# The last layer of a graph network spread over four steps with six input slots, and five matrix products of zeros per step

### What is the reference?

```python
def _layernorm(x, axis=-1, eps=1e-05):
    m = jnp.mean(x, axis=axis, keepdims=True)
    v = jnp.var(x, axis=axis, keepdims=True)
    return (x - m) / jnp.sqrt(v + eps)
...
    def _L3_gnn_ref(x, src, dst, W):
...
        h_in = x
        agg = jax.ops.segment_sum(x[src], dst, num_segments=N_NODES)
        h = agg @ W.T
        h = jax.nn.relu(h)
        h = h + h_in
        return h
    edge_index = jnp.stack([src, dst])
    x = _layernorm(x + _L0_gnn_ref(x, edge_weight, src, dst, ...
    x = _layernorm(x + _L1_gnn_ref(x, edge_index, edge_weight1, ...
    x = _layernorm(x + _L2_gnn_ref(x, edge_index, edge_weight1, ...
    x = _layernorm(x + _L3_gnn_ref(x, src, dst, L3_gnn_W), axis=-1)
    return x
```

### What does the change do?

The layer's tiles are spread over four steps. In step c TensorE centers tile c-2, multiplies tile c-1 by the weights, then runs five 128x512 products of a tile of zeros into a PSUM bank that nothing reads, and then transposes tile c; the products are left out where there is no tile c or no tile c-1. ScalarE and VectorE are ordered to match, and the normalization is of tile c-3. The inputs get six slots instead of two, the output rows three instead of two, and the scatter on GpSimd is that of tile c-5 instead of c-2. `psY`, `psE` and `reluT` are doubled. VectorE writes the tile of zeros once at the start, and TensorE waits for it. What is computed for each tile stays.

```diff
--- before.py
+++ after.py
@@ -1584,36 +1584,39 @@
         sb = lambda name, shape, dt=F32: ctx.enter_context(nc.sbuf_tensor("f_" + name, shape, dt))
         bank = lambda name: ctx.enter_context(nc.psum_tensor("f_" + name, [P, TILE], F32))
         table = io["x3"]
-        xs, x3r = sb("xs", [P, 2, TILE]), sb("x3r", [P, 2, TILE])
-        cont = sb("cont", [P, 2, TILE], U8)
-        red, reluT = sb("red", [P, 2, TILE]), sb("reluT", [P, TILE])
+        in_slots, out_slots, out_lag = 6, 3, 5
+        xs, x3r = sb("xs", [P, in_slots, TILE]), sb("x3r", [P, in_slots, TILE])
+        cont = sb("cont", [P, in_slots, TILE], U8)
+        red, reluT = sb("red", [P, 2, TILE]), sb("reluT", [P, 2, TILE])
         pre, sq = sb("pre", [P, 2, TILE]), sb("sq", [P, TILE])
         var, lnv, rstd = sb("var", [P, 4]), sb("lnv", [P, 4]), sb("rstd", [P, 4])
-        xo = sb("xo", [P, 2, TILE])
-        psT = [bank(f"psT{k}") for k in range(2)]
-        psY, psE = bank("psY"), bank("psE")
-        src_landed, x3_landed, cont_landed, scattered = [[sem(f"{n}{s}") for s in range(2)] for n in (
-            "src_landed", "x3_landed", "cont_landed", "scattered")]
+        xo = sb("xo", [P, out_slots, TILE])
+        psT, psY, psE = ([bank(f"{n}{k}") for k in range(2)] for n in ("psT", "psY", "psE"))
+        idle, ps_idle, idle_products = sb("idle", [P, TILE]), bank("ps_idle"), 5
+        src_landed, x3_landed, cont_landed = [[sem(f"{n}{s}") for s in range(in_slots)] for n in (
+            "src_landed", "x3_landed", "cont_landed")]
+        scattered = [sem(f"scattered{s}") for s in range(out_slots)]
         (turned, red_ready, y_ready, relu_ready, e_ready, pre_ready, sq_ready, var_ready,
          lnv_ready, rstd_ready, out_ready) = map(sem, (
              "turned", "red_ready", "y_ready", "relu_ready", "e_ready", "pre_ready",
              "sq_ready", "var_ready", "lnv_ready", "rstd_ready", "out_ready"))
+        idle_zero = sem("idle_zero")
         block = ctx.enter_context(nc.Block())
 
         @block.gpsimd
         def _(pool):
             def step(t):
-                now, old = t.tile(0), t.tile(2)
+                now, old = t.tile(0), t.tile(out_lag)
                 if now:
-                    s = now.slot
-                    wait(pool, src_landed[s], 64 * now.half)
-                    wait(pool, turned, now.n - 1)
+                    s = now.at(in_slots)
+                    wait(pool, src_landed[s], 64 * now.turn(in_slots))
+                    wait(pool, turned, now.n - in_slots + 1)
                     for j in range(4):
                         pool.indirect_dma_start(out=quarters(xs[:, s, :])[j], out_offset=None, in_=table,
                                                 in_offset=edge_index(h.src_row, now.n, j)).then_inc(src_landed[s], 16)
                 if old:
-                    s = old.slot
-                    wait(pool, scattered[s], 64 * old.half)
+                    s = old.at(out_slots)
+                    wait(pool, scattered[s], 64 * old.turn(out_slots))
                     pool.wait_ge(out_ready, old.n + 1)
                     for j in range(4):
                         pool.indirect_dma_start(out=io["out"], out_offset=edge_index(h.end_i, old.n, j),
@@ -1621,99 +1624,115 @@
                                                 in_offset=None, bounds_check=NODE_ROWS - 1,
                                                 oob_is_err=False).then_inc(scattered[s], 16)
 
-            run_pool_steps(2, step)
-            for s in range(2):
-                pool.wait_ge(scattered[s], 64 * tiles_in_slot(s))
+            run_pool_steps(out_lag, step)
+            for s in range(out_slots):
+                pool.wait_ge(scattered[s], 64 * tiles_in_slot(s, out_slots))
 
         @block.sync
         def _(sp):
             def step(t):
                 now = t.tile(0)
-                wait(sp, pre_ready, now.n - 1)
-                sp.dma_start(by_row(x3r[:, now.slot, :]), edge_rows(table, now.n)).then_inc(x3_landed[now.slot], 16)
-                wait(sp, red_ready, now.n - 1)
-                sp.dma_start(cont[:, now.slot, :], h.cont_flat[:, bass.ds(now.n * TILE, TILE)].to_broadcast([P, TILE])
-                             ).then_inc(cont_landed[now.slot], 16)
+                s = now.at(in_slots)
+                wait(sp, pre_ready, now.n - in_slots + 1)
+                sp.dma_start(by_row(x3r[:, s, :]), edge_rows(table, now.n)).then_inc(x3_landed[s], 16)
+                wait(sp, red_ready, now.n - in_slots + 1)
+                sp.dma_start(cont[:, s, :], h.cont_flat[:, bass.ds(now.n * TILE, TILE)].to_broadcast([P, TILE])
+                             ).then_inc(cont_landed[s], 16)
 
             run_steps(sp, 0, step)
 
         @block.tensor
         def _(pe):
+            pe.wait_ge(idle_zero, 1)
+
             def step(t):
-                now, last = t.tile(0), t.tile(1)
+                now, last, old = t.tile(0), t.tile(1), t.tile(2)
+                if old:
+                    pe.wait_ge(relu_ready, old.n + 1)
+                    wait(pe, pre_ready, old.n - 1)
+                    for o, x in zip(quarters(psE[old.slot]), quarters(reluT[:, old.slot, :])):
+                        ins = nc.tensor.matmul(o, x, h.w["center"][:, :], start=True, stop=True)
+                    ins.then_inc(e_ready, 1)
+                if last:
+                    pe.wait_ge(red_ready, last.n + 1)
+                    wait(pe, relu_ready, last.n - 1)
+                    nc.tensor.matmul(psY[last.slot][:, :], h.w["w3t"][:, :], red[:, last.slot, :],
+                                     start=True, stop=True).then_inc(y_ready, 1)
+                if now and last:
+
+                    for _ in range(idle_products):
+                        nc.tensor.matmul(ps_idle[:, :], h.w["ident"][:, :], idle[:, :], start=True, stop=True)
                 if now:
-                    s = now.slot
-                    pe.wait_ge(src_landed[s], 64 * (now.half + 1))
+                    s = now.at(in_slots)
+                    pe.wait_ge(src_landed[s], 64 * (now.turn(in_slots) + 1))
                     wait(pe, red_ready, now.n - 1)
-                    for o, x in zip(quarters(psT[s]), quarters(xs[:, s, :])):
+                    for o, x in zip(quarters(psT[now.slot]), quarters(xs[:, s, :])):
                         ins = nc.tensor.transpose(o, x, h.w["ident"][:, :])
                     ins.then_inc(turned, 1)
-                    pe.wait_ge(red_ready, now.n + 1)
-                    wait(pe, relu_ready, now.n)
-                    nc.tensor.matmul(psY[:, :], h.w["w3t"][:, :], red[:, s, :], start=True, stop=True).then_inc(y_ready, 1)
-                    pe.wait_ge(relu_ready, now.n + 1)
-                    wait(pe, pre_ready, now.n)
-                    for o, x in zip(quarters(psE), quarters(reluT)):
-                        ins = nc.tensor.matmul(o, x, h.w["center"][:, :], start=True, stop=True)
-                    ins.then_inc(e_ready, 1)
-
-            run_steps(pe, 0, step)
+
+            run_steps(pe, 2, step)
 
         @block.scalar
         def _(act):
             nc.scalar.preload_act_table_set(LN_EXP)
 
             def step(t):
...
+                last, old, oldest = t.tile(1), t.tile(2), t.tile(3)
                 if last:
...
+                    act.wait_ge(y_ready, last.n + 1)
+                    wait(act, e_ready, last.n - 1)
+                    nc.scalar.activation(reluT[:, last.slot, :], psY[last.slot][:, :], ACT.Relu).then_inc(relu_ready, 1)
+                if oldest:
+                    act.wait_ge(var_ready, oldest.n + 1)
+                    wait(act, rstd_ready, oldest.n)
                     nc.scalar.activation(lnv[:, :], var[:, :], ACT.Ln, bias=h.eps[:, :],
                                          scale=1.0 / P).then_inc(lnv_ready, 1)
...
+                    act.wait_ge(lnv_ready, oldest.n + 1)
+                    wait(act, out_ready, oldest.n)
                     nc.scalar.activation(rstd[:, :], lnv[:, :], ACT.Exp, scale=-0.5).then_inc(rstd_ready, 1)
...
+                if old:
+                    act.wait_ge(pre_ready, old.n + 1)
+                    wait(act, var_ready, old.n)
+                    nc.scalar.activation(sq[:, :], pre[:, old.slot, :], ACT.Square).then_inc(sq_ready, 1)
+
+            run_steps(act, 3, step)
 
         @block.vector
         def _(dve):
+            nc.vector.memset(idle[:, :], 0.0).then_inc(idle_zero, 1)
+
             def step(t):
...
+                now, old, oldest = t.tile(0), t.tile(2), t.tile(3)
+                if oldest:
+                    dve.wait_ge(sq_ready, oldest.n + 1)
+                    wait(dve, rstd_ready, oldest.n)
                     nc.vector.tensor_reduce(var[:, :], by_row(sq[:, :]), AX_X, ALU.add).then_inc(var_ready, 1)
+                if old:
+                    s = old.at(in_slots)
+                    dve.wait_ge(e_ready, old.n + 1)
+                    dve.wait_ge(x3_landed[s], 16 * (old.turn(in_slots) + 1))
```

(44 more changed lines are left out.)

### What did one profiled run look like?

The page is one execution under the profiler, slowest core; times in us unless marked ns, Lnnn a source line. Parts: engine busy times, 40 slices in busy tenths (PEclk is TensorE's granted clock), DMA queues, the critical chain, the costliest instruction groups (busy, mean ns, idle before and its releaser), DMA issues. The chain is left out here.

```text
span 3933.7 us, 50732 instructions
## 1 busy us (share of the span) xinstructions
PE 2914.2 (74%) x15206; PEld 1967.0 (50%) x15206; DVE 2510.5 (64%) x2925; ACT 2039.7 (52%) x3316; POOL 2076.7 (53%) x1966
## 2 busy tenths in 40 slices
PE   8588887858887776887787678999999875444433
PEld 3255555536555554666666424666666554222222
DVE  6366776747676674777777614998989996222222
ACT  0155655635554554777677536777877775111111
POOL 0467766546666645555555366545545101666665
PEclk9899998979888997999999889999999997555555
DMA  5244444435454544555555314667666663222221
GB/s 174 65 123 150 143 145 131 137 109 159 153 159 142 157 136 139 183 176 178 185 182 168 116 45 122 183 186 192 181 178 180 178 185 115 57 60 66 68 62 55
DMA packets 434622, 543.17 MB, mean 138 GB/s; under 512 B 59775, under 2 KB 252471, under 8 KB 434354
## 3 DMA queue, kind: packets, MB, share of 16 engines
q1 hardware_dynamic: 366430, 415.44, 34.1%
q0 software_dynamic: 62720, 124.71, 11.0%
q10 hardware_dynamic: 5332, 1.32, 0.2%
HBM read 350.28 MB, written 194.86 MB: 139 GB/s over the span
## 5 line engine op out<-in xcount | busy, mean ns | idle before, releaser
L1116 POOL DMA_INDIRECT g_xd_xs<-table_x,dst_row x196 | 230.0, 1173 | 366.0 <-PE g_psT L1181 244.5
L520 POOL DMA_INDIRECT xd_xs<-in_x,dst_i x196 | 225.5, 1150 | 267.5 <-POOLq L141 131.3
L1612 POOL DMA_INDIRECT f_xs<-table_x,src_row x196 | 189.0, 964 | 314.7 <-POOLq L1040 255.3
L720 POOL DMA_INDIRECT c_xs<-table_h,src_row x196 | 186.8, 953 | 283.0 <-PE c_psT L826 188.0
L720 POOL DMA_INDIRECT c_xs<-table_x,src_row x196 | 210.4, 1074 | 222.0 <-PE c_psT L826 71.7
L1653 PE MATMUL f_psY<-f_red,w_w3t 128*128 128x512 f32 x98 | 95.0, 1070 | 262.2 <-DVE f_red L1701 231.3
L1619 POOL DMA_INDIRECT out<-f_xo,end_i x196 | 197.2, 1006 | 155.4 <-DVE f_xo L1707 94.9
L1713 DVE SCALAR_TENSOR_TENSOR f_pre<-f_x3r,f_psE 128x512 f32<-128x512 f32 x49 | 33.7, 688 | 349.3 <-DMA g_xn<-table_x 181.1
L1116 POOL DMA_INDIRECT g_xd_xs<-table_x,src_row x196 | 222.1, 1133 | 59.8 <-issue 59.8
L847 PE MATMUL c_psQ<-c_xdT,w_q 128*128 128x512 f32 x196 | 131.2, 756 | 157.0 <-ACT c_xdT L885 148.7
L720 POOL DMA_INDIRECT c_xd<-table_h,dst_row x196 | 214.0, 1092 | 59.8 <-issue 59.8
(11 more groups left out here) (313 smaller groups left out, 9067.6 us busy)
## 6 DMA issues: line engine op xcount, KB each, us to landing
g_share<-shares SPq DMA_DIRECT2D x196, 192.0 KB
xn<-in_x SPq DMA_DIRECT2D x49, 512.0 KB
table_x<-xo SPq DMA_DIRECT2D x49, 512.0 KB
c_xn<-table_x SPq DMA_DIRECT2D x49, 512.0 KB
table_h<-c_xo SPq DMA_DIRECT2D x49, 512.0 KB
c_xn<-table_h SPq DMA_DIRECT2D x49, 512.0 KB
c_x1r<-table_x SPq DMA_DIRECT2D x49, 512.0 KB
table_x<-c_xo SPq DMA_DIRECT2D x49, 512.0 KB
```

What stands on the lines that cost most here:

```text
L520: pool.indirect_dma_start(out=quarters(xd_xs[:, s, k, :])[j], out_offset=None, in_=x0, in_offset=edge_index(columns, now.n, j)).then_inc(l ...
L720: pool.indirect_dma_start(out=quarters(rows[:, s, :])[j], out_offset=None, in_=table, in_offset=edge_index(columns, now.n, j)).then_inc(la ...
L1116: pool.indirect_dma_start(out=quarters(xd_xs[:, s, k, :])[j], out_offset=None, in_=table, in_offset=edge_index(columns, now.n, j)).then_in ...
L1612: pool.indirect_dma_start(out=quarters(xs[:, s, :])[j], out_offset=None, in_=table, in_offset=edge_index(h.src_row, now.n, j)).then_inc(sr ...
```

### How long did it take before?

| what | us |
|---|---|
| time before, median of 3 runs (lowest to highest) | 3926.69 (3925.02 to 3938.61) |
| the profiled execution's own time, and its span | 3935.75, 3933.7 |
| PE (TensorE) busy, share of the span | 2914.2, 74% |
| DVE (VectorE) busy | 2510.5, 64% |
| POOL (GpSimd) busy | 2076.7, 53% |
| ACT (ScalarE) busy | 2039.7, 52% |
| mean granted TensorE clock, share of full speed | 0.866 |

### What was expected?

GpSimd's issue was to become the last layer's limit: 3323.9 + 504 + 8.8 us gives 3836, against 3933.7. With 15 us lost at the start, 97 - 15 = 82 us saved: 3845 us, 8 times in 10 between 3830 and 3878.

### What happened to the run time?

The edit hardly moved the run time (+0.49%).

| | before | after |
|---|---|---|
| time, median of 42 runs each, in us (lowest to highest) | 3927.87 (3903.43 to 3948.58) | 3945.89 (3926.17 to 3973.63) |
| ratio after to before, 95% interval | | 1.0049 (1.0036 to 1.0062) |
| span of the profiled execution | 3933.7 | 3939.4 |
| the layer, first gather to the last scatter's end | 601.1 | 625.2 |
| GpSimd's waits for scaled rows in the layer | 94.9 in 17 stops | 115.5 in 18 stops |

The kernel is slower by 0.49%, about 19 us, and the interval leaves out 1. The layers ahead of the changed one are the same code; in the profiled execution of after they ended some 20 us earlier, which lies within the spread of the runs, so the layer is compared by its own length.

A forecast was written before the change was run, and what follows sets the result against it.

The forecast's parts named there:

- GpSimd's issues: Last layer, GpSimd: 392 issues took 386.2 us; with 0.30 us between two of them about 504 us, 10.3 per tile.
- 15 us were taken: Start of the last layer: PE has stood idle, first steps run slowly, the first scatter comes late; 15 us lost.
- full speed nearly throughout: TensorE in the last layer: zeros bring PE to about the 75% busy share seen at clock 0.90; high clock expected nearly throughout.
- two slots and a chain taken whole: Last layer: these stand behind some 97 us of GpSimd waits, a late load stalling all; six slots and four steps remove both.
- The 97 us: Last layer: 601.1 us less about 504 us of GpSimd issue, some 97 us of waits; 82 saved after 15 for the start.
- counted as free: TensorE, last layer: six products per step take 6.7 us at full clock, under GpSimd's 10.3, or 12.4 us at half, over it.
- The stated way to be slower: Last layer: clock stays near half, 49 steps of about 15.6 us PE take 764 us, time near 4090; slower 0.05.
- late loads: Last layer: with two slots and a chain taken almost whole through each step, a late load stalls all of it.

### Why was the prediction wrong?

The forecast was 3845 us, 82 us saved; measured were about 19 us lost, 1.0049 of before (1.0036 to 1.0062). The main cause: GpSimd's stops, in which it waits for scaled rows that it can scatter, did not go but grew from 94.9 to 115.5 us, because they hang on results of TensorE that become known late while GpSimd issues indirect DMAs without a break. That a loss came of it and not a small gain goes with the products of zeros: without them the kernel took 0.9949 of before.

**What held.** GpSimd's issues were sized rightly: 392 of them in the layer, 387.5 us after the change and 386.2 us before. That the stops are most of what separates the layer's 601.1 us from the 504 us that GpSimd's issues alone take held as well: they grew by 20.6 us, most of the 24.1 us by which the layer grew. For the start of the layer, where the first scatter comes late, 15 us were taken; GpSimd's stop ahead of that scatter was 11.3 us. The zeros did raise the clock in the layer, to 0.80 against 0.59 without them and 0.52 before, though not to full speed nearly throughout. TensorE did not become the limit: with the scatters left out, the same step with all five zeros took 7.3 us at a clock of 0.95, under GpSimd's 10.3.

**The step that failed: that two slots and a chain taken whole make the stops, and that six slots and four steps take them away.** The stops have another cause. While GpSimd issues indirect DMAs one behind the other, what TensorE has done becomes known to the other engines late: after the change the transposes of one tile ended at 3612.08 us by their row, and the scan that uses them began at 3629.68, 3.6 us after GpSimd had run out of work. GpSimd runs until it has no scaled rows left, because those hang on the late signal; then it stands, the signal comes, and a chain of 6.1 us (2.9 us before the change) passes ahead of the next scatter. More slots and a longer lead let it run longer before it stands: the longest lateness of a transpose rose from 11.3 to 24.0 us. By themselves, without the zeros, they took the stops only from 94.9 to 63.6 us.

That GpSimd's unbroken issue is the cause is shown by one added wait. With GpSimd pausing about 2.4 us per tile until its gather has landed, no transpose in the old kernel with its two slots and old chain was over 1.2 us late, and the stops fell from 94.9 to 3.7 us. In the new kernel the same pause left one late transpose, in the unbroken run of gathers at the start; leaving out the scatters, so that GpSimd had time to stand in every tile, did the same. The pauses and the stops that were left cost no less than the stops had: 115.4 us against 94.9 in the old kernel, which took 1.0062 of before with the pause, and 116.8 against 115.5 us in the new one, which took 1.0055. The 97 us that the prediction took for removable are, in every kernel run with its scatters, paid for the most part in one way or the other.

**The zeros were counted as free, since 6.7 us of products (five of zeros and a real one) fit in GpSimd's 10.3 us per tile. They cost about 1%.** Without them the four steps and the slots give 0.9949 of before (0.9925 to 0.9973), some 20 us of the 82 forecast. With them the kernel lost that and 19 us more. Cut to a quarter of their length they cost as much, 1.0055 (1.0016 to 1.0094), so it is not in proportion to the time that they take. What else about them makes the stops more or longer is not settled.

**The stated way to be slower** was a clock near half and steps of 15.6 us. It did not happen: the clock was 0.80, and the layer's 625.2 us over 49 tiles are 12.8 us a step.

**How it could have been seen.** The rows of the kernel before had it: VectorE waited 181.1 us in 13 waits for "DMA g_xn", a tile of another layer, at places where it needs a product of TensorE. The prediction took this for late loads. The Trainium skill, "Perfetto Trace Analysis", section "Summary: the profiler window per engine type", says that TensorE's reported window ends at an estimated end and hides the actual one. The trace agrees that a row's end is not when the result is known: in the case above it and the first use lie 17.6 us apart.

### What carries over to other kernels?

Where a wait is put down to a tile that has nothing to do with the instruction, list what it really needs and compare each producer's row with the first use; a TensorE row can end long before its result is known. Before deepening buffers behind an engine that issues indirect DMAs, try one wait that makes that engine pause once per tile: if lateness elsewhere goes away, more lead will bring little (here 20 us of 82). Work that fits an engine's idle time is not free for that reason; take it out once and time it.

### What did the runs show of the hardware?

- TensorE's results were known late only while GpSimd issued indirect DMAs without a break: transposes up to 11.3 us with two slots, 24.0 us with six, 25.2 us with six and no zeros. In the kernel before, 14 of the 15 transposes that were over 8 us late were used 3.1 to 3.7 us after GpSimd's last issue; with six slots some of the signals came within a run of issues. With a pause of about 2.4 us in each tile the transposes were used within 0.3 us in the new kernel and 1.2 us in the old one, but for the first gathers.
- The lateness set in only some way into a run. In the kernel before, all 30 results of TensorE that were used over 2 us late (15 transposes, 15 centerings) ended at the 15th issue of an unbroken run (no gap over 1 us) or later, and the 113 that ended in the first 14 issues were used within 1.7 us. With six slots it set in earlier. The pause cut the runs to 8 issues, and in those no transpose was late.
- Whether TensorE itself stands still or only its signal is held is open. At 3629.65 and 3629.74 us, 0.09 us apart, the trace of the new kernel records the signals of the transposes and of the eight products behind them, which by their rows end 1.0 us apart; elsewhere two such signals came 2.9 us apart. No run tells which, nor whether GpSimd's issuing or its transfers on their way hold TensorE up, since the pause ends both.
- The Trainium skill, "SBUF — State Buffer", section "Who interferes with whom", says of SBUF's ports that PE and ACT never wait on anyone. No run here tests the ports. What the runs show is that TensorE's results can wait, by some path, while GpSimd issues (24.0 us in the new kernel).
